# A reordered lead-in, a loop written out, and the first FFN product with its sides swapped

### What is the reference?

```python
x = x + xattn(layernorm(x), ctx_512, Wq, Wkv, Wo)
xf = layernorm(x).reshape(-1, 256)
out_shared = square(relu(xf @ Ws1)) @ Ws2          # 256 -> 128 -> 256
logits = xf @ Wr                                   # 256 -> 8
top_vals, top_idx = top_k(logits, 2)
prob = trunc(onehot-weighted softmax(top_vals))    # nearly always all zero
out = x + out_shared + routed(prob)
```

### What was edited?

Three things are edited. The loop is written out, so that all 32 steps are straight code. The lead-in is reordered: three more key products and the first exponentials of batch 0 come ahead of step 0, the first values are projected into another bank, the key maximum is taken after the query scale, and stores and loads of keys and queries change order. In the FFN the hidden layer is computed with the weights stationary, so that it comes out transposed and `relu_transposed` goes; the logits become four products of eight columns each.

```diff
-EARLY = 10
+EARLY = 13
...
-    for s in range(first, LOOP_FROM):
-        call(Batch(0, s))
-    with eng.Fori(LOOP_FROM // UNROLL, LOOP_TO // UNROLL) as i:
-        for k in range(UNROLL):
-            call(Batch(i, k))
-    for s in range(LOOP_TO, last):
+    for s in range(first, last):
         call(Batch(0, s))
...
             def squares(f):
-                act.wait_ge(hT_done, f.at(1, 1))
-                nc.scalar.activation(hT[:, :], M0[:, 0:S], ACT.Square).then_inc(hT_ready, 1)
+                act.wait_ge(hr_ready, f.at(1, 1))
+                if (f - 1).exists:
+                    act.wait_ge(ffn_done, (f - 1).at(1, 1))
+                nc.scalar.activation(hT[:, :], hr[:, :], ACT.Square).then_inc(hT_ready, 1)
...
+            act.wait_ge(k_scale, 1)
+            high_keys(0)
             q_high(b0)
-            act.wait_ge(k_scale, 1)
-            for n in range(2):
-                high_keys(n)
+            high_keys(1)
...
-            v_copy(b0)
-            later_keys(9)
+            v_copy(b0, M0)
+            for n in range(9, EARLY):
+                later_keys(n)
+            exps(b0, 0)
...
-            def relu_rows(f):
+            def hidden_layer(f):
+
                 pe.wait_ge(ynT_ready, f.at(1, 1))
-                project(M1, ynT, w1r, h_done)
-
-            def relu_transposed(f):
-                pe.wait_ge(hr_ready, f.at(1, 1))
+                for k in range(2):
+                    nc.tensor.matmul(M1[:, 0:S], w1r[:, k, 0:F], ynT[:, k, :], start=(k == 0), stop=(k == 1))
                 for t in range(2):
-                    last = nc.tensor.transpose(M0[:, t * P:(t + 1) * P], hr[:, t, :], ident[:, :])
-                last.then_inc(hT_done, 1)
+                    for k in range(2):
+                        last = nc.tensor.matmul(M1[:, S + t * NE:S + (t + 1) * NE], ynT[:, k, t * P:(t + 1) * P],
+                                                w1r[:, k, F:F + NE], start=(k == 0), stop=(k == 1))
+                last.then_inc(h_done, 1)
...
             pe.wait_ge(q_scaled, 1)
             pe.wait_ge(xnT_ready, 1)
             query_half(b0, 0)
+            query_half(b0, 1).then_inc(q_done, 1)
             bound_sum(1)
-            query_half(b0, 1).then_inc(q_done, 1)
...
+            pe.wait_ge(k32_ready, 6)
+            values_projected(b0, M0)
+            key_products(9)
             pe.wait_ge(mh_ready, 1)
-            values_projected(b0)
-            key_products(9)
-            pe.wait_ge(v_copied, 1)
             pe.wait_ge(v_scale, 1)
             maxima_scores(b1, 0)
+            key_products(10)
+            pe.wait_ge(max_ready, 5)
+            maxima_scores(b1, 1)
+            pe.wait_ge(v_copied, 1)
+            for n in range(11, EARLY):
+                key_products(n)
             scores(b0, 0)
             scores(b0, 1)
```

More of the change, by code:

```diff
@@ L84, in index @@
         return self.i * UNROLL + self.k
-LOOP_FROM, LOOP_TO = 8, 28
 UNROLL = 4
@@ L200, in build @@
         ynT = sb("ynT", [P, 2, S])
-        hr = sb("hr", [P, 2, F])
+        hr = sb("hr", [P, S])
         hT = sb("hT", [P, S])
@@ L220, in build @@
         M0, M1 = pb("M0", 512), pb("M1", 512)
-        key_bank = [psS[0], psS[1], psO[0], psO[1], M0, psO[0], psO[1], M0, psO[0], psO[1]] + [M0] * (2 * NKC - EARLY)
-        key_tenant = [None] * 5 + [2, 3, 4, 5, 6, 7] + list(range(EARLY, 2 * NKC - 1))
+        key_bank = [psS[0], psS[1], psO[0], psO[1], M0, psO[0], psO[1], M0] + psO + psO + [M0] * (2 * NKC - EARLY + 1)
+        key_tenant = [None] * 5 + [2, 3, 4, 5, 6, 8, 9, 7] + list(range(EARLY - 1, 2 * NKC - 1))
         bound_sums = [psA[:, 1000:1001], psA[:, 1001:1002], psA[:, 1002:1003]]
@@ L264, in build @@
         h_done, hr_ready, logits_ready = sem("h_done"), sem("hr_ready"), sem("logits_ready")
-        hT_done, hT_ready = sem("hT_done"), sem("hT_ready")
+        hT_ready = sem("hT_ready")
         ffn_done, out_ready = sem("ffn_done"), sem("out_ready")
@@ L291, in load_x, with store_keys @@
                              x_t[:, bass.ds(b.index(), 1)].rearrange("p n j d -> p (n j) d")).then_inc(x_in[b.par], DMA)
[L293 to L298, removed]
+            def store_keys(chunk, n):
+                src, done = ((kth, kth_ready), (kth, kth_ready), (ktl, ktl_ready))[n]
+                cols = slice(chunk * KC, (chunk + 1) * KC)
+                sp.wait_ge(done, 2 * (chunk + 1))
+                sp.dma_start(kt_d[:, n, cols].rearrange("(h p) c -> p h c", p=P), src[:, :, cols]).then_inc(kt_stored, DMA)
             kt_rows = kt_d.rearrange("r n (b k) -> (r n) b k", k=NK).rearrange("(i r) b k -> r i b k", r=HR)
@@ L350, in _ @@
             store_q(b0, qh, 2)
-            store_keys(0)
+            store_keys(0, 0)
+            store_keys(0, 1)
             sp.wait_ge(ql_ready, 1)
             store_q(b0, ql, 1)
+            store_keys(0, 2)
             sp.wait_ge(pad_stored, 2 * DMA)
@@ L356, in _ @@
             sp.wait_ge(kst_ready, 2 * DMA)
+            sp.wait_ge(qt_stored[0], PARTS * DMA)
+            stack_q(b0)
             sp.wait_ge(kt_stored, PARTS * DMA)
             load_kst(b0)
-            sp.wait_ge(qt_stored[0], PARTS * DMA)
-            stack_q(b0)
             store_maxima(b0)
@@ L370, in step @@
                     sp.wait_ge(kt_stored, c.k * PARTS * DMA)
-                if not isinstance(c.i, int) and c.k == 0:
+                if c.k == NKC:
                     sp.wait_ge(kt_stored, NKC * PARTS * DMA)
@@ L397, in step @@
                 if isinstance(c.i, int) and 1 <= c.k <= LATE:
-                    store_keys(c.k)
+                    for n in range(PARTS):
+                        store_keys(c.k, n)
                 if a.exists:
@@ L495, in diagonal_keys @@
             def diagonal_keys(b):
-                if isinstance(b.i, int) and b.k == LOOP_FROM + 2:
-                    pool.wait_ge(kth_ready, 2 * NKC)
                 if (b - 2).exists:
@@ L501, in diagonal_keys @@
                 for h in range(2):
-                    if isinstance(b.i, int) and b.k % KB == 0 and b.k < LOOP_FROM + 2:
+                    if b.k % KB == 0:
                         pool.wait_ge(kth_ready, 2 * (b.k // KB) + h + 1)
@@ L605, in maxima_copied, with v_copy @@
                 nc.scalar.activation(mh[:, :], psA[0:H, 0:S], ACT.Copy, scale=2.0 ** -MTOP).then_inc(mh_ready, 1)
-            def v_copy(m):
+            def v_copy(m, bank=psA):
                 act.wait_ge(v_done, m.at(1, 1))
@@ L610, in v_copy @@
                     act.wait_ge(v_masked, (m - 1).at(1, 1))
-                nc.scalar.activation(vf[:, :, :], psA[:, 0:NBLK * HD].rearrange("p (n c) -> p n c", c=HD),
+                nc.scalar.activation(vf[:, :, :], bank[:, 0:NBLK * HD].rearrange("p (n c) -> p n c", c=HD),
                                      ACT.Copy).then_inc(v_copied, 1)
@@ L623, in relu @@
                 act.wait_ge(h_done, f.at(1, 1))
-                nc.scalar.activation(hr[:, :, :], M1[:, 0:2 * (F + NE)].rearrange("p (j f) -> p j f", j=2)[:, :, 0:F],
-                                     ACT.Relu).then_inc(hr_ready, 1)
+                nc.scalar.activation(hr[:, :], M1[:, 0:S], ACT.Relu).then_inc(hr_ready, 1)
             def logits_copied(f):
@@ L629, in logits_copied @@
                 nc.scalar.activation(logits[:, bass.ds(f.index() * 2, 2), :],
-                                     M1[:, 0:2 * (F + NE)].rearrange("p (j f) -> p j f", j=2)[:, :, F:F + NE],
-                                     ACT.Copy).then_inc(logits_ready, 1)
+                                     M1[:, S:S + 2 * NE].rearrange("p (j e) -> p j e", j=2), ACT.Copy).then_inc(logits_ready, 1)
             def squares(f):
-                act.wait_ge(hT_done, f.at(1, 1))
-                nc.scalar.activation(hT[:, :], M0[:, 0:S], ACT.Square).then_inc(hT_ready, 1)
+                act.wait_ge(hr_ready, f.at(1, 1))
+                if (f - 1).exists:
+                    act.wait_ge(ffn_done, (f - 1).at(1, 1))
+                nc.scalar.activation(hT[:, :], hr[:, :], ACT.Square).then_inc(hT_ready, 1)
             for dst, src in ((wq[:, :, :], wq_d), (ident[:, :], ident_d)):
@@ L665, in step @@
                     x_copied(a)
+                if c.exists and not opening(c):
+                    exps(c, 0)
                 if c.exists:
-                    exps(c, 0)
                     exps(c, 1)
-                if opening(c):
-                    later_keys(EARLY)
                 if a.exists:
@@ L677, in step @@
                 if opening(c):
-                    later_keys(EARLY + 1)
+                    later_keys(EARLY)
                 if c.exists:
@@ L682, in step @@
                 if opening(c):
-                    later_keys(EARLY + 2)
-                    later_keys(EARLY + 3)
+                    later_keys(EARLY + 1)
                 if f.exists:
@@ L688, in step @@
                     exps(c, 4)
-                if opening(c):
-                    later_keys(EARLY + 4)
-                if c.exists:
```

(80 more changed lines are left out.)

### Where does the old version spend its time?

How to read it: one execution, slowest core, us unless ns; L and a number is a source line. 1 busy time by engine, 2 the same in 40 slices (tenths; PEclk the granted TensorE clock), 3 DMA queues, 4 the chain that set the end, 5 groups by cost and what they waited for, 6 DMA issues and landing times.

```text
span 421.2 us, 14560 instructions
## 1 busy us (share of the span) xinstructions
PE 399.4 (95%) x4330; PEld 343.3 (82%) x4330; DVE 378.4 (90%) x889; ACT 333.6 (79%) x691; POOL 274.9 (65%) x429
## 2 busy tenths in 40 slices
PE   8767899999999999999999999999999999998993
PEld 4445788898898888888888888889988898886772
DVE  6856899999999999999999999999999999987677
ACT  1548878988888888898888888888888888888841
POOL 5573878888886677666666667766666666733311
PEclk9999999999999999999999999999999999999998
DMA  8674788867776666666655566666665566554001
GB/s 276 181 159 99 183 188 204 197 171 153 174 196 169 158 166 165 162 154 151 149 129 135 137 159 161 166 159 154 150 133 134 138 148 160 138 143 99 27 26 50
DMA packets 131908, 63.20 MB, mean 150 GB/s; under 512 B 39808, under 2 KB 131296, under 8 KB 131872
## 3 DMA queue, kind: packets, MB, share of 16 engines
q1 hardware_dynamic: 130576, 61.08, 58.9%
q10 hardware_dynamic: 1296, 1.68, 1.2%
HBM read 35.04 MB, written 24.81 MB: 142 GB/s over the span
## 4 chain that ended last, share of the span: by engine, by line
PE 85%; DVE 5%; ACT 3%; DMA 3%; issue 2%; SPq 1%; DVEq 0%; ACTq 0%
PE M L1149 20%; PE M L1161 12%; PE psO L1108 12%; PE M L1140 9%; PE psS L1089 9%; PE psA L1120 8%; PE M L1197 6%; PE M L1191 2%; PE psA L1133 2%; PE psA L1134 2%; PE psA L1127 2%; DMA zw<-in_z 2%; ACT ph L587 1%; DMA qst<-mh 1%; ACT psS L589 1%
## 5 line engine op out<-in xcount | busy, mean ns | idle before, releaser
L871 DVE TENSOR_TENSOR pl<-psS,ph 128x512 f16<-128x512 f32 x192 | 120.9, 643 | 17.9 <-ACT psS L589 15.8
L587 ACT ACTIVATE ph<-psS,sscale 128x512 f16<-128x512 f32 x192 | 123.8, 645 | 2.1 <-PE psS L1089 2.0
L589 ACT ACTIVATE psS<-psS,sscale 128x512 f32<-128x512 f32 x192 | 118.5, 617 | 0.0
L880 DVE TENSOR_REDUCE nm<-psA 128x8 f32<-128x616 f32 x126 | 97.8, 776 | 6.4 <-PE psA L1120 5.9
L504 POOL TENSOR_TENSOR kbd<-kth,headmask 128x616 f16<-128x616 f32 (+1 forms) x64 | 76.6, 1218 | 7.3 <-ACT kth L574 4.3
L1108 PE MATMUL psO<-vh,ph 128*128 128x34 f16 (+1 forms) x704 | 73.1, 178 | 0.6 <-DVE pl L871 0.5
L1108 PE MATMUL psO<-vh,pl 128*128 128x34 f16 (+1 forms) x704 | 72.5, 177 | 0.0
L1108 PE MATMUL psO<-vl,ph 128*128 128x34 f16 (+1 forms) x704 | 72.5, 177 | 0.0
L484 POOL TENSOR_TENSOR vm<-vf,vmask 128x336 f32<-128x336 f32 x32 | 24.3, 759 | 66.7 <-ACT vf L611 66.3
L1089 PE MATMUL psS<-qst,kst 128*128 128x256 f16 x352 | 64.0, 271 | 2.2 <-DMA qst<-mh 2.2
L1108 PEld LDWEIGHTS psO<-vh,ph 128*128 128x128 f16 x704 | 61.0, 96 | 4.2 <-DVE pl L871 1.2
(11 more groups left out here) (134 smaller groups left out, 796.4 us busy)
## 6 DMA issues: line engine op xcount, KB each, us to landing
qst<-qt_scratch SPq DMA_DIRECT2D x32, 288.0 KB, 3.6
X<-in_x SPq DMA_DIRECT2D x32, 256.0 KB, 3.9
qt_scratch<-qh SPq DMA_DIRECT2D x64, 128.0 KB, 1.9
out<-ost SPq DMA_DIRECT2D x32, 256.0 KB, 2.8
qst<-qt_scratch SPq DMA_DIRECT2D x32, 240.0 KB, 4.2
qt_scratch<-ql SPq DMA_DIRECT2D x32, 128.0 KB, 1.8
zc<-in_zz SPq DMA_DIRECT2D x32, 90.0 KB, 3.5
qst<-mh SPq DMA_DIRECT2D x32, 88.0 KB, 2.7
```

The costliest lines, as they stand in the source:

```text
L587: nc.scalar.activation(ph[:, e, 0:n, :], src, ACT.Exp, scale=sscale[:, 0:1])
L589: nc.scalar.activation(src, src, ACT.Exp, scale=sscale[:, 0:1]).then_inc(ph_ready, 1)
L871: nc.vector.tensor_tensor(pl[:, e, 0:n, :], psS[e][:, 0:n * S].rearrange("p (n q) -> p n q", n=n), ph[:, e, 0:n, :], ALU.subtract).then_in ...
L880: nc.vector.tensor_reduce(nm[:, t, 8 * h:8 * h + 8].rearrange("p (g h) -> p g h", g=2), src, AX.X, ALU.max, negate=True).then_inc(max_read ...
```

### What were the times without the change?

| what | before |
|---|---|
| median of three runs (lowest to highest) | 425.02 us (424.14 to 425.76) |
| the profiled execution's own time; its span | 423.05 us; 421.2 us |
| TensorE matmul busy, share of the span | 399.4 us, 95% |
| VectorE, ScalarE, GpSimd busy | 378.4, 333.6, 274.9 us |
| chain that ended last: TensorE, VectorE, ScalarE, DMA | 85%, 5%, 3%, 3% |
| mean granted clock of TensorE | 0.997 |
| TensorE busy in 0 to 30 us; 30 to 44.7; 44.7 to 67.5 | 22.24; 12.12; 21.53 us |
| TensorE busy in 67.5 to 372 us (304.5 us) | 304.2 us |
| TensorE busy in 372 to 421.2 us (49.2 us) | 39.27 us |
| the same line one batch later, no loop turn between (62.86, 74.52 us) | 11.66 us |

### What was predicted before the run?

The prediction took TensorE's products to bound the steady stage and a chain of small steps and transfers the lead-in. 425 + 12 (FFN) - 1.5 (loop turns) - 4 (lead-in) gave 431.5 us, predicted as 431 us, range 422 to 436 us.

### Faster or slower?

Change in run time: +3.8%.

The changed kernel took 440.62 us (median of four runs, 440.05 to 442.39); the kernel before took 424.58 us beside it. The ratio is 1.0384 with a 95% interval from 1.0341 to 1.0427: slower by 16 us. The profiled execution took 441.11 us with a span of 439.3 us, 18.1 us more than the span before.

A forecast was written before the change was run, and what follows sets the result against it.

The forecast's parts named there:

- the swapped product: FFN's first product: hidden product plus logits take 1.71 us, replacing 1.27 us, so 0.44 us more in each batch.
- The 0.25 us: FFN in each batch: time the two transposes of the hidden rows hold TensorE, 205.00 to 205.25 us, counted as removed.
- the case that the forecast had worked out: Whole kernel: 425 us plus 12 us for the FFN, less 1.5 and 4 us of gains, gives 431.5 us.
- the 5.5 us booked: Gains outside the FFN: 1.5 us from removing five loop turns and 4 us from reordering the start of the kernel.
- The price of a short product: FFN logits: eight records of eight columns each cost a float32 weight load of 0.105 us, 0.84 us in all.
- The rival in the forecast: FFN: float32 loads streaming at 0.07 us or less, only 5 us more, kernel 421 us; chance of over 0.5% faster 0.16.
- a batch costs what its products cost; the other engines have slack: Steady stage, 67.5 to 372 us: TensorE is busy without a gap and its products alone set each batch's time.
- 12 us for 0.44 us in 32 batches: FFN over all batches: total extra cost taken as 12 us, since the lead-out may hide some.
- 1.5 us for the loop turns: Steady stage: a batch with a loop turn took 11.88 against 11.66 us; removing five turns gives back about 1.5 us.
- 4 us for the lead-in: Kernel start: three key products moved into a TensorE wait give 2.4 us, earlier query scale and stores 1.6 us.

### Why the forecast had the direction and not the size

The change made the kernel slower by 16 us because of the FFN's first product. With that product alone put back and the new lead-in and the straight loop kept, the kernel took 418.0 us instead of 440.6 us. The 22.6 us have two parts: 14.3 us of more work on TensorE, and 8.3 us for a wait on ScalarE's copy of the projected values and for a weight load laid bare. The forecast had only the first.

**The work: right, in part by luck.** The forecast held that the swapped product costs 0.44 us more a batch: 1.71 us (0.87 for the hidden product, 0.84 for eight weight loads) against 1.27 us (1.02, and 0.25 for the transposes). Measured on the chain are 0.96 + 0.79 = 1.75 us against 1.02 + 0.31 = 1.33 us, 0.42 us more; three terms were off by 0.05 to 0.09 us and cancelled. The hidden product takes more than the second product's 0.87 us because it follows products of 34 columns: its first two records start 0.30 us apart, the others 0.21 us, and the load of the first record begins only 0.03 us before the record itself. The 0.25 us ran from the start of the first transpose and left out that it started late, 0.07 us after the product before it, where such products follow one another at 0.03 us. With the value projection moved between the hidden product and the logits, and ScalarE's copy of the values ahead of its relu, a batch took 12.13 us against 11.67 us with the old product, and the kernel 432.3 us. That is the case that the forecast had worked out, 431.5 us; it came so near because the work cost 14.3 us instead of 12 us while the gains came out larger than the 5.5 us booked.

**The price of a short product: right.** The swap turns eight records of 136 columns into eight of 8 columns, but each keeps its float32 weight load, and eight loads take 0.79 us, 0.10 us each. Making the logits 64 columns wide left the time at 441.1 us, where paying for the columns would have made it 452 us. So narrow products saved nothing, and the four records of the hidden columns came on top. That it is the load, and not some other fixed price of a record, is borne out by the first of the eight: its load began under the last hidden product, and it holds TensorE for only 0.03 us before the second starts, where from the second on they start 0.11 us apart. The Trainium skill, page "TensorE: Matmul & The Clock Gate", section "LDWEIGHTS (loading the stationary operand)", gives a load as the tile's column count divided by 1.2, in ns, which is an estimate of 107 ns for 128 columns; the 0.11 us from one such product to the next in this trace is close to it. The rival in the forecast, a load of 0.07 us or less in a stream and a time of 421 us, fell on this.

**What failed: "a batch costs what its products cost; the other engines have slack".** That was so before the change, but ScalarE had hardly any slack at one place. The two transposes had stood between the value projection and the next bound products, which need the same bank after ScalarE has copied the values out. In the trace of the kernel before, that copy ended 0.05 to 0.09 us ahead of the bound products' load in 23 of 27 batches, so taking away 0.31 us of transposes that ran beside it pointed to a wait of some 0.2 us; the forecast did not look there. With the transposes gone, only 0.46 us of other products were left. ScalarE's copy (0.46 us, and the handovers) outlasts them, and TensorE waits 0.2 us for it in each batch. Besides, the value projection now follows products of 8 columns, which hide little of its first weight load: it takes 0.69 instead of 0.57 us. Together that is the 0.31 us by which a batch of 12.45 us exceeds one of 12.13 us. Moving the value projection ahead of the logits took both away and gave 8.3 us back. Putting two idle transposes back in the old place cost nothing (440.9 us), which shows that the time of the transposes, booked as 0.25 us saved, was not saved in this order.

**The other terms.** The forecast set 12 us for 0.44 us in 32 batches, as the lead-out might hide some. It hid nothing: between the kernel with the value projection moved and the one with the old product lie 14.3 us in the timed runs and 14.4 us in the spans of the traces, 12.6 in the 27 batches of the steady stage and 1.8 in the lead-out. The gains were put at 1.5 us for the loop turns and 4 us for the lead-in; the traces show 1.2 us in the batches, 3.2 us in the lead-in and 0.6 us in the lead-out, 5.0 us, and the timed runs 7.4 us (5.7 to 8.6 us by the interval of the ratio). The part beyond the traces goes with the executions of the kernel before that were timed beside it: two with a mean granted clock of 0.997 and 0.998 took 423.5 and 423.9 us, five with 0.988 to 0.991 took 425.3 to 426.0 us, and the profiled one, at 0.997, took 423.05 us. Against the first two the gain is 5.5 to 5.9 us, near the 5.0 us of the traces and the 5.5 us of the forecast. Why the others had the lower clock stays open.

In the medians of the timed runs it is 425.45 - 7.4 + 14.3 + 8.3 = 440.6 us. These are successive differences of the same four medians, so that they close proves nothing further.

### What carries over to other kernels?

Price a float32 product by the longer of its columns and its stationary tile's load (0.11 us a record here), and look at the neighbours: a group of short products also lays bare the load of whatever follows it. Work that is taken from the bounding engine is saved only if nothing waits in its shadow, so ask of each removed piece which copy on another engine ran beneath it, and how long before its consumer that copy ended: here it was 0.08 us, and 0.31 us was taken away. Where such a wait appears, put independent work between the producer and the consumer: here that, with the bare load covered by the same move, was worth 8.3 us with no work removed.

### What did the runs show of the hardware?

Eight columns and 64 columns cost a float32 product of one 128x128 stationary tile the same within 0.01 us a record (0.79 and 0.84 us for eight); in both traces the records follow one another at 0.11 us. For half-precision tiles the load is far cheaper: eighteen products of 34 or 17 columns took 0.46 us, 0.026 us each, weight loads included. The Trainium skill, page "TensorE: Matmul & The Clock Gate", section "Weight-path perf modes — Fast Weight Load (FWL) and DoubleRow", says that the fast weight load is not used for float32 inputs, and these two prices agree with that.

The traces of the kernel before and of the changed kernel have a granted clock of 1.00, the upper level of 2.4 GHz, in the whole steady stage and less on average in the lead-out (0.98 and 0.97). In the kernel before the drop lies in the last microseconds: from 415 to 421 us, where TensorE is busy for 0.19 us only and stands idle for 4.6 us at a stretch, the mean is 0.82.
